# Reordering the projection and split work ahead of the attention steps of a cross-attention and mixture-of-experts kernel

**Trace summary.** The page is one execution under the profiler, slowest core; times in us unless marked ns, Lnnn a source line. Parts: engine busy times, 40 slices in busy tenths (PEclk is TensorE's granted clock), DMA queues, the critical chain, the costliest instruction groups (busy, mean ns, idle before and its releaser), DMA issues.

```text
span 152.0 us, 2357 instructions; the slowest of 8 cores (150.1 to 152.0 us)
## 1 busy us (share of the span) xinstructions
PE 139.4 (92%) x917; PEld 96.6 (64%) x917; DVE 123.2 (81%) x160; ACT 99.0 (65%) x101; POOL 1.5 (1%) x16
## 2 busy tenths in 40 slices
PE   0989979977899799999999999999999999999992
PEld 0426367646567377777777777777777777777781
DVE  0454967897998889999999989898998989898341
ACT  3045068477999589994949679494959769480210
POOL 2000000000000100000000000000000000000000
PEclk9999999999999999999999999999999999999999
DMA  5999999999300999999999999999999999100001
GB/s 131 211 298 257 348 393 323 306 336 328 140 4 13 334 297 302 306 325 351 321 358 351 338 356 336 330 369 332 347 343 354 341 326 392 71 0 0 0 0 54
DMA packets 6277, 39.23 MB, mean 258 GB/s; under 512 B 692, under 2 KB 892, under 8 KB 2044
## 3 DMA queue, kind: packets, MB, share of 16 engines
q1 hardware_dynamic: 6268, 39.10, 77.0%
HBM read 38.90 MB, written 0.20 MB: 257 GB/s over the span
## 4 chain that ended last, share of the span: by engine, by line
PE 68%; DMA 10%; DVE 8%; ACT 5%; issue 4%; SPq 2%; ACTq 0%
PE g_bank L951 20%; PE u_bank L951 20%; PE y_bank L972 18%; DMA w_v<-in_w_qv 10%; PE at_bank L962 2%; PE acc_bank L860 2%; PE s_bank L841 1%; ACT probs L424 1%; ACT w_hi L382 1%; SPq L311 1%; PE lg_bank L1001 1%; DVE ms L550 1%; PE g_bank L1001 1%; DVE kn L575 1%; DVE wv_lo L636 1%
## 5 line engine op out<-in xcount | busy, mean ns | idle before, releaser
L540 DVE TENSOR_TENSOR w_lo<-raw,w_hi 128x2048 fp32r<-128x2048 f32 x33 | 74.5, 2283 | 0.1
L382 ACT ACTIVATE w_hi<-raw 128x2048 fp32r<-128x2048 f32 x31 | 57.3, 1913 | 0.0
L510 ACT ACTIVATE a_hi<-at_bank 128x400 fp32r<-128x400 f32 x11 | 5.6, 505 | 25.1 <-PE at_bank L962 25.1
L972 PE MATMUL y_bank<-w_hi,a_hi 128*100 128x512 f32 x40 | 15.8, 395 | 0.0
L972 PE MATMUL y_bank<-w_hi,a_lo 128*100 128x512 f32 x40 | 15.7, 393 | 0.0
L972 PE MATMUL y_bank<-w_lo,a_hi 128*100 128x512 f32 x40 | 15.7, 392 | 0.0
L951 PE MATMUL u_bank<-w_hi,h_hi 128*100 128x512 f32 x44 | 14.4, 408 | 0.0
L951 PE MATMUL g_bank<-w_hi,h_hi 128*100 128x512 f32 x44 | 13.9, 396 | 0.3 <-ACT h_hi L493 0.3
L951 PE MATMUL g_bank<-w_lo,h_hi 128*100 128x512 f32 x44 | 13.8, 394 | 0.0
L951 PE MATMUL g_bank<-w_hi,h_lo 128*100 128x512 f32 x44 | 13.7, 393 | 0.0
L951 PE MATMUL u_bank<-w_lo,h_hi 128*100 128x512 f32 x44 | 13.7, 392 | 0.0
(11 more groups left out here) (143 smaller groups left out, 188.3 us busy)
## 6 DMA issues: line engine op xcount, KB each, us to landing
raw<-in_w_moe SPq DMA_DIRECT2D x33, 1024.0 KB, 15.3
ck<-in_ck SPq DMA_DIRECT2D x4, 448.0 KB, 7.7
w_q<-in_w_qv SPq DMA_DIRECT2D x2, 512.0 KB, 11.8
w_v<-in_w_qv SPq DMA_DIRECT2D x2, 512.0 KB, 16.0
head_sb<-in_head SPq DMA_DIRECT2D x1, 352.0 KB, 3.3
out<-x SPq DMA_DIRECT2D x2, 100.0 KB
```

Source lines behind the costliest of these rows:

```text
L382: nc.scalar.activation(part(u, 0)[:, :, :], raw[raw_index(u)][:, :, :], ACT.Copy).then_inc(hi_made, 1)
L510: nc.scalar.activation(a_parts[j % 2][0][:, :, :].rearrange("p k t -> p (k t)"), at_bank[:, j % 2, 0:FT * N], ACT.Copy).then_inc(a_hi_made, 1)
L540: nc.vector.tensor_tensor(part(u, 1)[:, :, :], raw[raw_index(u)][:, :, :], part(u, 0)[:, :, :].bitcast(F32), ALU.subtract).then_inc(lo_mad ...
L972: last = nc.tensor.matmul(y_bank[0:N, :], a_parts[j % 2][a][:, f, :], part(u, b)[:, f, :], start=(j == 0 and f == 0 and n == 0), stop=(j = ...
```

**Old kernel.**

- time, median of 3 executions: 153.99 us (153.33 to 154.0)
- the profiled execution's time: 153.84 us
- its span on the slowest core; on all cores: 152.0 us; 150.1 to 152.0 us
- granted TensorE clock, every core: 0.998 to 1.0
- busy share of the span: TensorE, VectorE, ScalarE: 92%, 81%, 65%
- TensorE busy in 19 to 32 us; 32 to 48 us; 53 to 150 us: 11.37 of 13; 13.90 of 16; 96.18 of 97 us
- VectorE busy in the same three stretches: 10.16; 14.62; 85.19 us
- ScalarE busy in the same three stretches: 9.04; 14.14; 66.61 us
- DMA share in the same three stretches: 0.99; 0.46; 0.79
- three matmuls of one k-tile of V: 0.23 us from start to start, 0.40 us each

**Reference program.**

```python
def xattn(x, context, Wq, Wk, Wv):              # 32 heads of 16; x 100x512, context 361x512
    q = x @ Wq.T
    kv = concatenate([context @ Wk.T, context @ Wv.T], -1).reshape(b, m, 32, 16, 2)
    k, v = kv[..., 0], kv[..., 1]               # keys take the even columns of the pair, values the odd
    q, k = rmsnorm(q), rmsnorm(k)
    attn = softmax(einsum("bhnd,bhmd->bhnm", q, k) * 16 ** -0.5)
    return einsum("bhnm,bhmd->bhnd", attn, v)

x = x + xattn(layernorm(x), ctx_2048, Wq, Wk, Wv)
h = layernorm(x)                                # then 16 experts of 352, the best 6 weighted
y = sum(cw[:, e] * ((silu(h @ w_gate[e].T) * (h @ w_up[e].T)) @ w_down[e].T) for e in range(16))
return x + y
```

**Modification.** On ScalarE the squares of the queries come ahead of the first hi part of the value weights, the second hi part comes behind the squares of keys 1, the queries' hi part comes ahead of the second half of keys 0's turns, and V 0 and V 2 are copied out earlier in the list. On VectorE the second lo part of the key weights comes ahead of the norming of keys 0, and the sums of keys 1 come behind the queries' lo part. The second bank of the queries' turns is copied by VectorE and no longer by ScalarE. On TensorE the first scores come ahead of the second half of V 1, and V 2 is cut in four slices of one k-tile that stand between transposes, scores and values. The order of the attention steps is the same.

```diff
@@ scalar
             key_weights_hi(1)
+            squares(1)
             value_weights_hi(0)
-            squares(1)
-            value_weights_hi(1)
             rsqrt_guess(1)
             squares(2)
+            value_weights_hi(1)
+            squares(3)
             evacuate(0, 0)
+            query_hi()
             evacuate(0, 1)
-            squares(3)
-            query_hi()
+            copy_v(0)
+            evacuate(1, 0)
             rsqrt_guess(2)
-            evacuate(1, 0)
-            evacuate(1, 1)
-            copy_v(0)
             exps(0)
             copy_v(1)
             exps(1)
             evacuate(2, 1)
+            copy_v(2)
             split_hi(0)
             exps(2)
             exps(3)
-            copy_v(2)
             evacuate(3, 1)
@@ vector
             newton_steps(0)
+            key_weights_lo(1)
             normed(0)
             key_parts(0)
-            key_weights_lo(1)
+            sums(1)
             value_weights_lo(0)
-            sums(1)
-            sums(2)
             newton_steps(1)
             normed(1)
             value_weights_lo(1)
             query_lo()
+            sums(2)
             sums(3)
+            evacuate(1, 1)
             newton_steps(2)
@@ tensor
             project_v(0, range(KT // 2))
             project_v(1, range(KT // 2))
-            project_v(2, range(1))
             project_v(0, range(KT // 2, KT))
             stack_transposes(1)
-            project_v(1, range(KT // 2, KT))
+            project_v(2, range(1))
             pe.wait_ge(consts, CONSTS_V)
             scores(0)
+            project_v(1, range(KT // 2, KT))
             project_v(2, range(1, 2))
             stack_transposes(2)
             scores(1)
+            project_v(2, range(2, 3))
             values(0)
             scores(2)
+            project_v(2, range(3, KT))
             stack_transposes(3)
             values(1)
             scores(3)
-            project_v(2, range(2, KT))
             scores(4)
```

**After the run.** The edit cost 2.8% of the run time.

The changed kernel takes 158.42 us (median of 6 executions) against 153.94 us for the kernel before (6 executions). The ratio is 1.0277, with a 95% interval of 1.0242 to 1.0311: slower by about 4.3 us. The ratio compares fast executions alone, here two of the six (157.79 and 158.56 us), and one of those left out took 174.26 us, with two cores of one die at clocks of 0.80 and 0.82.

A forecast was written before the change was run, and what follows sets the result against it. The end of the attention steps counts, bound by VectorE's list up to 33.8 us and ScalarE's from 36.8 us. Keys 1's turns gain 0.7 us, the wait for V 2 gives it back: 153.8 us, 153.0 to 154.5 us.

The forecast's parts named there:

- The step that failed: Attention steps on ScalarE: same 4.46 us of work to the fifth exponential, reordered; it starts at 41.3 us again, end hardly moves.
- The rival that was named: VectorE's list 0.8 us longer up to keys 1's stack: copy_v(2) starts at 37.65 us, time 154.8 us; slower by over 0.5%: 0.14.
- The early gains: Before the attention steps: queries' turns some 2 us sooner, scores(0) almost 3 us, but later steps need keys 1 and 2.
- Keys 1's turns 0.7 us sooner: TensorE's transposes of keys 1, bound by VectorE's list: at 33.05 us instead of 33.79.
- ScalarE's wait for V 2: copy_v(2), now ahead of the first expert hi part, waits for TensorE's transposes, scores, slices and values: 33.05 + 3.8 = 36.85 us.

**Why the prediction was wrong.**

The forecast was 153.8 us, within 153.0 to 154.5 us; measured were 158.42 us.

**The main cause.** The change took six matmuls (1.4 us) of V 2 out of the place ahead of the fifth scores. Nothing stood in for them: TensorE had 1.77 us with no work there on every core, among attention steps whose matmuls are small, and on some cores the granted clock then went from 1.0 to 0.5, which is 1.2 GHz, for up to 10 us (42 to past 52 us on the slowest core). There an attention step took 1.35 us in place of 0.81. Measured from the end of the queries' projection, the eight dummy matmuls ahead of the experts (the warm-up matmuls) began after 29.7 us on a core that kept the clock and after 33.9 us on the slowest: 4.2 us. With V 2's matmuls and its copy put back and all else of the change kept, the kernel took 153.7 us (ratio 0.9991). With six dummy matmuls in the empty time and the change otherwise whole, it took 154.11 us (1.0037). With the earlier place of V 2's matmuls and copy as the only change to the kernel before, it took 157.68 us (1.0237). Dummies in another gap of TensorE, 1.3 us long and some 7 us earlier, left it at 157.74 us (1.0244). The Trainium skill, in TensorE: Matmul & The Clock Gate, section "What's actually happening", says that recent activity of the array sets its clock and that the throttled state is the default. The Trainium skill says in the section "HAM oscillation" of the same page that pauses between groups of matmuls bring the throttle back, and the pauses of its example are waits of about 3 to 5 us for transfers. The rows here agree on both, and on the two levels, 0.5 and 1.0; but here a pause of 1.77 us was enough on some cores.

**The step that failed.** The prediction said that the work from V 2's copy to the fifth exponential is the same, only in another order, that this exponential starts at 41.3 us again, "and the end hardly moves". The first two parts held: it started at 41.17 us on the slowest core. The third took for granted that what follows runs at the pace of before, and that failed: a step took 1.35 us and not 0.81. TensorE wasn't the bound at 38 to 40 us, so its matmuls there looked free to move; that the clock could fall without them had no term in the sum and no place among the rivals. The rival that was named, VectorE's list 0.8 us longer and 154.8 us, didn't happen, and it wasn't the strongest one.

**The early gains.** The prediction had the queries' turns some 2 us sooner and the first scores almost 3 us sooner. Both came: counted from the end of the queries' projection, the turns moved from 9.6 to 7.7 us and the first scores from 12.5 to 9.5 us (seven of eight cores before, all eight after). It said that they don't matter, since keys 1 and 2 are what the later steps need. That is right, as the 153.7 us with V 2 put back show.

**Keys 1's turns 0.7 us sooner.** From the slowest core before to the slowest after they came 1.0 us sooner (33.79 to 32.77 us), where 33.05 us was reckoned. That this is near is in part luck, for it was read against one core of the kernel before, on which ScalarE waited 4.4 us for the value weights to land (1.0 to 3.9 us on the others) and the turns came 14.7 us after the queries' projection. On six of the other seven cores they came 13.5 to 13.6 us after it, and TensorE didn't wait for VectorE there: its own matmuls stood ahead of the turns without a gap. So it isn't so on most cores that VectorE's list was the bound up to these turns, as the prediction said. In the changed kernel the turns come after 13.5 us on all cores, and TensorE waits 1.3 us for VectorE ahead of them. The gain was there for the late cores and not for the others.

**ScalarE's wait for V 2.** The wait was foreseen and sized well: the chain of transposes, scores, slices and values ahead of the copy was put at 3.8 us and took 3.9 us (32.77 to 36.68 us). Since the gain that was to pay for it didn't exist on most cores, it became a small loss: from keys 1's turns to the experts' warm-up matmuls it is 16.2 us on the cores at full clock, where it was 15.4 us on six of eight before. From the end of the queries' projection to the experts' warm-up matmuls every core of the kernel with the dummies takes 29.7 us; the kernel with V 2 put back takes 28.8 to 29.1 us, and the kernel before 28.9 us on four cores and 29.3 to 30.1 us on the other four. That difference of up to 0.8 us goes with the 0.4% that the kernel with the dummies is slower.

**What stays open.** Cores with the same empty time fared in three ways: no fall, a short one (0.989, core 2 at 0.5 for 3 us) or a long one (0.967). The wait of TensorE was 1.77 us on all of them. With the dummies in the gap every core kept 0.997 to 1.0 in nine of ten executions; with V 2 put back seven of ten did, and in one other a single core showed 0.989. What picks among no fall, a short and a long one wasn't tried. Nor was it tried how little work in the gap would do.

**What to carry to other kernels.**

Before moving TensorE's work out of a stretch where another engine is the bound, look at what TensorE does there without it. If a gap opens among small matmuls, as this one of 1.77 us, weigh what the steps behind it would take at half the clock, and leave bulk work, or a few dummy matmuls, in the gap. On eight cores timed by the slowest, a fall that strikes two of them is paid every time. And read a gain off several cores: a wait on the slowest one can be that core's own.

**What the runs showed of the hardware.**

An empty time of 1.77 us was enough on some cores. On the slowest core TensorE was busy 0.23 us in 2 us, then 1.63 us in the next 2 us, and only then did the clock fall; it stayed at 0.5 for some 10 us although the rows show TensorE busy 2.00 of 2 us from 44 to 52 us. On core 2 the clock fell while the gap was ending (0.81 in 39 to 40 us) and was back at 0.98 in 43 to 44 us; on core 0, with the same gap, it stayed at 1.00. The dummies that prevented the fall were six float16 matmuls of zeros, 1.47 us in all. A gap of 1.31 us some 7 us earlier stood unfilled on all cores of the two kernels whose later gap was filled, and their cores kept 0.997 to 1.0 in the executions from which their ratios come; filling it alone left the time at 157.74 us.
